# Attention's row maxima and softmax sums turned by 32x32 transposes on VectorE instead of through TensorE

### Which function is being tuned?

```python
def _L0_xattn_ref(memory, query, b, seq_len):
    Q = _split_heads(query, NUM_HEADS) * dh ** (-0.5)
    logits = jnp.einsum('bhqd,bhkd->bhqk', Q, Kh) + b
    logits = logits + MASK_VALUE * (1.0 - valid)[:, None, None, :]
    weights = jax.nn.softmax(logits, axis=-1)
    out = jnp.einsum('bhqk,bhkd->bhqd', weights, Vh)
...
x = x + jnp.tanh(g_xattn[0]) * _L0_xattn_ref(ctx_2048, _layernorm(x, axis=-1), L0_xattn_b, itok_Bx1_68_817)
x = x + jnp.tanh(g_ffn[0]) * _L0_ffn_ref(_layernorm(x, axis=-1), ...)
x = x + jnp.tanh(g_xattn[1]) * _L1_xattn_ref(ctx_2048, _layernorm(x, axis=-1), mask_BxS2_ik0, L1_xattn_b)
x = x + jnp.tanh(g_ffn[1]) * _L1_ffn_ref(_layernorm(x, axis=-1), L1_ffn_w_gate, L1_ffn_w_up, L1_ffn_w_down)
```

### What does the change do?

The maxima are turned by a 32x32 transpose on VectorE into `mx_rows` (partition 32i + c holds row c of the tokens of block i), and go to `qs` in four DMAs of 128 tokens for each group. For that, block `j` of the scores takes the tokens j, j + 4, j + 8, ... instead of 128 tokens in sequence. The product with ones is made for 32 partitions (one `i`) at a time, its columns ordered by head, `j` and token, and goes straight to one of the three banks of the scores; VectorE turns the result by a 32x32 transpose and takes the reciprocal of each 32nd column. The gate is multiplied in with the scaling of the values. Each of the two gaps has 12 slots instead of 14, the sums and the turning back are one slot earlier, and so are the jobs that follow a phase. The loads of `x` for the queries are three slots apart from the third sequence on.

```diff
@@ -52,7 +52,7 @@
 
-GAPS = 14, 14
+GAPS = 12, 12
 FIRST_SLOT, PREP_SLOT, FOLD_SLOT, FOLD_END = -30, -8, 4, 15
@@ -89,12 +89,10 @@
                     self.v[s + 4 * g + LAG_B + 1 + j] = ph, g, j
-                self.x[s + 4 * g + 4, 0] = "maxT", ph, g
                 self.put(self.sp_end, s + 4 * g + 4, "max_rows", ph, g)
                 end = s + 4 * g + LAG_B + 5
-                self.x[end, 1] = "sums", ph, g
-                self.put(self.d, end + 1, "sumT", ph, g)
-                self.put(self.d, end + 1, "back", ph, g)
+                self.put(self.d, end, "sums", ph, g)
+                self.put(self.d, end, "back", ph, g)
                 for k in (0, 1):
@@ -156,14 +154,15 @@
             for t in range(T):
-                self.put(self.sp, at + 2 * t - 3 if b else FIRST_SLOT, "x_load", "q0", b, t)
-                done = self.query(at + (2 if b else 1) * t, ph, t, "q0")
+                step = 3 if b > 1 else 2 if b else 1
+                self.put(self.sp, at + step * t - 3 if b else FIRST_SLOT, "x_load", "q0", b, t)
+                done = self.query(at + step * t, ph, t, "q0")
             assert done <= s - 5, (ph, done, s)
         for g in range(G):
             self.put(self.sp, s + 4 * g - 5, "q_rows", ph, g)
             if not layer:
                 self.put(self.sp, s + 4 * g - 5, "k_bias", b, g)
-        end = s + 4 * (G - 1) + LAG_B + 7 + 4 * (ph == 1)
+        end = s + 4 * (G - 1) + LAG_B + 6 + 4 * (ph == 1)
         for t in range(T):
@@ -243,9 +242,10 @@
     o_sb = sb("o_sb", [P, T, D], F32)
-    sums = sb("sums", [P, S], F32)
+    totals = sb("totals", [P, S], F32)
     nmax = sb("nmax", [P, 2, 16], F32)
-    mx = sb("mx", [P, 7 * T + P], F32R)
+    mx = sb("mx", [P, T, 32], F32R)
+    mx_rows = sb("mx_rows", [P, P], F32)
     rows = sb("rows", [P, S], F32R)
@@ -370,7 +370,7 @@
                 K = ROWS_BIAS if last else ROWS_QK
-                done = nc.tensor.matmul(d_bank(n), qs[0:K, g, k, P * j:P * j + P], kT[0:K, b % 2, 4 * g + k, :],
+                done = nc.tensor.matmul(d_bank(n), qs[0:K, g, k, j:S:T], kT[0:K, b % 2, 4 * g + k, :],
                                         start=(i == 0), stop=last)
@@ -412,20 +412,7 @@
                 pe.wait_ge(a_free, n - 1)
-            if kind == "maxT":
-                g = what[2]
-                pe.wait_ge(m_step, 2 * group(ph, g) + 2)
-                for j in range(T):
-                    done = nc.tensor.transpose(x_bank[:, P * j:P * j + P], mx[:, 8 * j:8 * j + P].bitcast(F32), ident[:, :])
-            elif kind == "sums":
-                g, hs = what[2], heads_of(ph)
-                pe.wait_ge(acc_step, plan.ADD["add", ph, g, 1, hs // 2 - 1] + 1)
-                for k in (0, 1):
-                    for h in range(hs):
-                        c = h if hs == 4 else 2 * k + h
-                        done = nc.tensor.matmul(x_bank[32 * c:32 * c + 32, :], ones[:, :], acc[:, k, h, :],
-                                                start=(hs == 2 or k == 0), stop=(hs == 2 or k == 1))
-            elif kind == "qT":
+            if kind == "qT":
                 t = what[2]
@@ -455,12 +442,15 @@
 
-        def sums_back(ph, g):
-            n = plan.D["sumT", ph, g]
-            taken(pe, ("sums", ph, g))
+        def sums(ph, g):
+            n, hs = plan.D["sums", ph, g], heads_of(ph)
+            pe.wait_ge(acc_step, plan.ADD["add", ph, g, 1, hs // 2 - 1] + 1)
             pe.wait_ge(d_free, n - 2)
-            for j in range(T):
-                done = nc.tensor.transpose(d_bank(n)[:, P * j:P * j + P], sums[:, P * j:P * j + P], ident[:, :])
+            for k in (0, 1):
+                both = acc[:, k, 0:hs, :].rearrange("p h (j i a) -> p i h j a", j=T, i=4)
+                for i in range(4):
+                    done = nc.tensor.matmul(d_bank(n)[32 * i:32 * i + 32, 0:P * hs].rearrange("p (h j a) -> p h j a", h=hs, j=T),
+                                            ones[:, :], both[:, i], start=(k == 0), stop=(k == 1))
             done.then_inc(d_full, 1)
@@ -492,7 +482,7 @@
 
-        return 16 * sum(heads_of(i) for i in range(ph + 1))
+        return 64 * (ph + 1)
 
@@ -521,19 +511,7 @@
             filled(act, what)
-            if kind == "maxT":
-                k = group(ph, what[2])
-                if k:
-                    was = divmod(k - 1, G)
-                    act.wait_ge(m_in[was[1]], max_rows(was[0]))
-                done = nc.scalar.activation(rows[0:8, :], x_bank[0:8, :], ACT.Copy)
-            elif kind == "sums":
-                k = group(ph, what[2])
-                if k:
-                    was = divmod(k - 1, G)
-                    act.wait_ge(d_full, plan.D["sumT", was[0], was[1]] + 1)
-                done = nc.scalar.activation(sums[:, :], x_bank, ACT.Copy)
-            elif kind == "qT":
+            if kind == "qT":
                 q_place_free(act, ph, what[2])
@@ -606,45 +584,38 @@
             if k:
+                dve.wait_ge(m_step, 3 * k)
+            nc.vector.tensor_copy(mx[:, :, 0:hs], values).then_inc(m_step, 1)
+            dve.wait_ge(m_step, 3 * k + 1)
+            nc.vector.tensor_tensor(mx[:, :, hs:2 * hs], values, mx[:, :, 0:hs].bitcast(F32), ALU.subtract).then_inc(m_step, 1)
+            dve.wait_ge(m_step, 3 * k + 2)
+            if k:
                 was = divmod(k - 1, G)
-                filled(dve, ("maxT", was[0], was[1]))
-            parts = mx[:, 0:8 * T].rearrange("p (t c) -> p t c", t=T)
-            nc.vector.tensor_copy(parts[:, :, 0:2 * hs:2], values).then_inc(m_step, 1)
-            dve.wait_ge(m_step, 2 * k + 1)
-            nc.vector.tensor_tensor(parts[:, :, 1:2 * hs:2], values, parts[:, :, 0:2 * hs:2].bitcast(F32),
-                                    ALU.subtract).then_inc(m_step, 1)
+                dve.wait_ge(m_in[was[1]], max_rows(was[0]))
+            nc.vector.transpose(mx_rows[:, :].rearrange("p (a j) -> p j a", j=T), mx[:, :, :].bitcast(F32)).then_inc(m_step, 1)
 
         def inverse(ph, g):
-            n, k, hs = plan.D["sumT", ph, g], group(ph, g), heads_of(ph)
-            layer = PHASES[ph][0]
+            n, k, hs = plan.D["sums", ph, g], group(ph, g), heads_of(ph)
             dve.wait_ge(d_full, n + 1)
             if k:
                 was = divmod(k - 1, G)
                 dve.wait_ge(d_free, plan.D["back", was[0], was[1]] + 1)
-            totals = d_bank(n).rearrange("p (t c r) -> p t c r", t=T, c=4)[:, :, :, 0]
-            inv = rinv[:, 0:T * hs].rearrange("p (t h) -> p t h", h=hs)
-            if hs == 2:
-                nc.vector.tensor_reduce(inv, totals.rearrange("p t (k h) -> p t h k", k=2), AX.X, ALU.add).then_inc(d_free, 1)
-                dve.wait_ge(d_free, n + 1)
-                nc.vector.reciprocal(inv, inv).then_inc(r_step, 1)
-            else:
-                nc.vector.reciprocal(inv, totals).then_inc(d_free, 1)
-                dve.wait_ge(d_free, n + 1)
-                dve.sem_inc(r_step, 1)
-            dve.wait_ge(r_step, 2 * k + 1)
-            nc.vector.tensor_scalar(rinv[:, 0:T * hs], rinv[:, 0:T * hs], gates[:, layer:layer + 1], None,
-                                    ALU.mult).then_inc(r_step, 1)
+            nc.vector.transpose(totals[:, 0:P * hs], d_bank(n)[:, 0:P * hs]).then_inc(d_free, 1)
+            dve.wait_ge(d_free, n + 1)
+            nc.vector.reciprocal(rinv[:, 0:T * hs].rearrange("p (t h) -> p h t", h=hs),
+                                 totals[:, 0:P * hs:32].rearrange("p (h t) -> p h t", h=hs)).then_inc(r_step, 1)
 
         def scaled(ph, g):
             n, k, hs = plan.D["back", ph, g], group(ph, g), heads_of(ph)
+            layer = PHASES[ph][0]
             dve.wait_ge(d_full, n + 1)
-            dve.wait_ge(r_step, 2 * k + 2)
+            dve.wait_ge(r_step, k + 1)
             if ph and g == 0:
                 dve.wait_ge(x_added, T * ph)
-            nc.vector.tensor_tensor(o_sb[:, :, P * g:P * g + P].rearrange("p t (h d) -> p t h d", h=hs),
-                                    d_bank(n).rearrange("p (t h d) -> p t h d", t=T, h=hs),
-                                    rinv[:, 0:T * hs].rearrange("p (t h) -> p t h", h=hs).unsqueeze(3).broadcast_to(
-                                        [P, T, hs, P // hs]), ALU.mult).then_inc(d_free, 1)
+            nc.vector.scalar_tensor_tensor(o_sb[:, :, P * g:P * g + P].rearrange("p t (h d) -> p t h d", h=hs),
+                                           d_bank(n).rearrange("p (t h d) -> p t h d", t=T, h=hs), gates[:, layer:layer + 1],
+                                           rinv[:, 0:T * hs].rearrange("p (t h) -> p t h", h=hs).unsqueeze(3).broadcast_to(
+                                               [P, T, hs, P // hs]), ALU.mult, ALU.mult).then_inc(d_free, 1)
 
@@ -725,7 +696,7 @@
                 was = divmod(group(ph, g) - 1, G)
-                filled(pool, ("sums", was[0], was[1]))
+                pool.wait_ge(d_full, plan.D["sums", was[0], was[1]] + 1)
```

(19 more changed lines are left out.)

### What does the profiler show before the change?

One profiled execution on the slowest core, in us unless ns is written; L12 is line 12 of the kernel. 1 busy time (PEld: TensorE's weight loads), 2 busy tenths in 40 slices (PEclk: granted clock), 3 DMA queues, 4 the chain that ended last, 5 costly groups with the idle time before them and its releaser, 6 DMA issues. The chain is left out here.

```text
span 2407.7 us, 28397 instructions
## 1 busy us (share of the span) xinstructions
PE 2070.9 (86%) x9663; PEld 1342.0 (56%) x9663; DVE 1434.2 (60%) x2184; ACT 1241.8 (52%) x1435; POOL 980.1 (41%) x1002
## 2 busy tenths in 40 slices
PE   2799699998999999989999676999999999049999
PEld 1554354544544544445445335788888777038887
DVE  3456247647556566575564438677656689975554
ACT  2355445646546456456465232222257756975554
POOL 3256545746738557467375343111113357000000
PEclk9999899999999999999999887999999999569999
DMA  7763358656755765665541515557459846945442
GB/s 193 199 136 73 101 142 172 155 139 162 172 142 132 174 155 154 141 174 144 148 120 41 152 35 202 201 193 257 154 192 320 299 152 246 339 155 166 159 151 84
DMA packets 239028, 398.79 MB, mean 166 GB/s; under 512 B 20458, under 2 KB 108666, under 8 KB 238108
## 3 DMA queue, kind: packets, MB, share of 16 engines
q1 hardware_dynamic: 238308, 395.92, 57.1%
q10 hardware_dynamic: 576, 1.05, 0.1%
HBM read 242.92 MB, written 153.21 MB: 165 GB/s over the span
## 5 line engine op out<-in xcount | busy, mean ns | idle before, releaser
L602 DVE TENSOR_REDUCE nmax<-psum 128x1 f32<-128x512 f32 x768 | 500.8, 685 | 390.1 <-PE psum L373 388.3
L731 POOL TENSOR_TENSOR acc<-p 128x1024 f32<-128x1024 f32 x192 | 455.4, 2382 | 235.7 <-PE psum L426 130.0
L510 ACT ACTIVATE p<-psum,key_bias 128x1024 f32<-128x1024 f32 x384 | 414.5, 1112 | 176.1 <-PE psum L389 161.1
L373 PE MATMUL psum<-kT,qs 102*128 102x512 f32 (+1 forms) x1024 | 393.2, 448 | 76.7 <-DVE nmax L602 42.9
L389 PE MATMUL psum<-qs,kT 98*128 98x512 f32 (+1 forms) x1024 | 315.6, 410 | 43.2 <-ACT cq L540 25.5
L373 PEld LDWEIGHTS psum<-kT,qs 102*128 102x128 f32 (+1 forms) x1024 | 193.5, 199 | 235.3 <-DVE nmax L602 129.6
L405 PE MATMUL psum<-p,v 128*32 128x512 f32 (+1 forms) x1536 | 283.7, 626 | 0.4 <-ACT p L510 0.4
L1331 PE MATMUL psum<-x_hl,gate_hl 128*128 128x512 f32 x1152 | 273.6, 396 | 4.9 <-issue 4.9
L1378 PE MATMUL psum<-w_hl,o_hl 128*128 128x512 f32 x1152 | 263.6, 391 | 4.8 <-issue 4.8
L1331 PE MATMUL psum<-x_hl,w_hl 128*128 128x512 f32 x1152 | 265.1, 392 | 1.2 <-ACT ev L1403 1.2
L389 PEld LDWEIGHTS psum<-qs,kT 98*128 98x128 f32 (+1 forms) x1024 | 190.8, 194 | 109.8 <-ACT cq L540 32.9
(11 more groups left out here) (137 smaller groups left out, 2470.8 us busy)
## 6 DMA issues: line engine op xcount, KB each, us to landing
qs<-q_parts SPq DMA_DIRECT2D x192, 256.0 KB
raw_up<-up SPq DMA_DIRECT2D x90, 512.0 KB, 4.5
q_parts<-cq SPq DMA_DIRECT2D x122, 256.0 KB, 3.1
kT<-k_parts SPq DMA_DIRECT2D x96, 256.0 KB
gate<-ev SPq DMA_DIRECT2D x48, 512.0 KB, 3.3
work<-gate SPq DMA_DIRECT2D x48, 512.0 KB, 6.0
up<-ev SPq DMA_DIRECT2D x48, 512.0 KB, 3.2
x<-in_x SPq DMA_DIRECT2D x64, 256.0 KB, 5.3
```

The source lines that it names most:

```text
L373: done = nc.tensor.matmul(d_bank(n), qs[0:K, g, k, P * j:P * j + P], kT[0:K, b % 2, 4 * g + k, :], start=(i == 0), stop=last)
L510: nc.scalar.activation(p[:, m % P_RING, 2 * pr:2 * pr + 2, :], pair(n), ACT.Exp, bias=key_bias[:, layer, b, kc:kc + 1]).then_inc(a_free, 1)
L602: nc.vector.tensor_reduce(nmax[:, group(ph, g) % 2, col:col + 1], d_bank(n), AX.X, ALU.max).then_inc(d_free, 1)
L731: nc.gpsimd.tensor_tensor(acc[:, k, hs, :], p[:, m % P_RING, hs, :], p[:, (m + 1) % P_RING, hs, :], ALU.add).then_inc(acc_step, 1)
```

### How long did it take before?

| what | value |
|---|---|
| time, median of 3 runs | 2413.77 us (2411.94 to 2414.85) |
| profiled execution, its own time | 2409.46 us |
| span of the profile | 2407.7 us |
| busy: TensorE, VectorE, ScalarE, GpSimd | 86%, 60%, 52%, 41% of the span |
| maxima of the scores, VectorE, L602 | x768, mean 685 ns |
| scores `S`, TensorE, L373 | x1024, mean 448 ns |
| their weight load, L373 | x1024, mean 199 ns |
| turned scores `ST`, TensorE, L389 | x1024, mean 410 ns |
| exponential, ScalarE, L510 | x384, mean 1112 ns |
| sum of two blocks, GpSimd, L731 | x192, mean 2382 ns |

### What did the forecast say?

TensorE was taken to bound the stretch where the change acts. The terms 82 - 13 - 10 + 5 gave a gain of 64 us, so 2350 us was forecast, with a range of 2315 to 2392 us.

### Did it help?

New time over old: 0.9843, so faster.

The changed kernel takes 2376.24 us (median of 4 runs, 2371.68 to 2380.93) beside 2414.31 us of the kernel before, run next to it: a ratio of 0.9843, with a 95% interval of 0.9817 to 0.9869. That is 38 us faster; 64 were forecast, and the time lies in the range.

What follows compares the result with a forecast made beforehand.

Steps and rivals of the forecast that it cites:

- 82 us of TensorE work: Four transposes of maxima and four of sums leave TensorE per group of heads: 1.28 us a group, 82 us for 64.
- Work taken from TensorE shortens the time nearly by itself: From 600 to 900 us TensorE is busy 278.33 of 300 us, so removed work should shorten the time almost fully.
- VectorE's added work costs 13 us: VectorE gains 0.3 to 0.8 us a group beside score banks; a third reaching TensorE costs 0.2 us, 13 us in all.
- Two slots fewer in each gap give back 5 us: In the two gaps, chains of latency, the two slots taken from each give back perhaps 5 us.
- 10 us of the gain are lost where TensorE already waits, mainly in the gaps: Some 10 us more of the gain is lost where TensorE already waits, mainly in the two latency-bound gaps.
- The rival, the stepped weight load: Scores' weight load at four-element step: at three times 0.2 us it costs 150 us, ending near 2500 us; slower 0.08.

### Why the prediction held in its time and failed in its steps

The time, 2376.2 us, was inside the stated range of 2315 to 2392 us, and 38 us were gained where 64 had been forecast, because TensorE's work is worth much in this kernel. With eight idle transposes a group put back on TensorE, and everything else of the change kept, the kernel took 2430.5 us, a ratio of 1.0077 for 0.9843: the removed work is worth 56 us (47 to 66). **That work is the cause of the gain.** The rest of the change, by the same run, costs 19 us (1.0077 of the kernel before). The forecast had put this rest at 18 us (13 for VectorE, 10 in old waits, 5 back from the gaps), but that it came near is luck: it consists of other things, as shown below. The miss in the sum is the removed work.

**"82 us of TensorE work" was 56.** The step took busy time for time. The four transposes of the maxima were booked at 0.66 us a group and those of the sums at 0.62, but a record of a matmul runs to its modelled end; the next work starts sooner. Eight of them held TensorE 0.96 us when put back, which is 61 us for 64 groups, and 56 us were measured. The Trainium skill (TensorE: Matmul & The Clock Gate, "Single matmul latency" and "Back-to-back issue gap") tells the same two lengths apart, latency with the drain and distance of starts; the trace agrees, with records of 270 to 290 ns for transposes that start about 0.12 us apart.

**"Work taken from TensorE shortens the time nearly by itself" held for that work, but the change as a whole cost time in the steady phases.** The middle 950 us, from the first maximum of layer 1 to the first one of its seventh sequence, with 48 of the 64 groups, became only 9 us shorter (949.7 to 940.6 us). This is not because less work is worth less there: with the work put back it took 985.4 us, so that the removed work is worth 45 us in it, 0.93 a group. What else came with the change costs 36 us there, the same 985.4 beside 949.7 us. (These are single profiled executions, and that of the kernel with the work put back ran 9 us above its median, so both figures may be some 9 us too high.) The forecast had no such term.

It is not more idle time of TensorE either, which fell from 77.7 to 65.9 us in the middle; it is work done at a lower clock, and 16 us of longer weight loads, which turned into idle time when they were taken away. The granted clock fell from 0.97 to 0.94 in the middle and from 0.94 to 0.87 in one phase of layer 0. At 0.03 of 945 us the clock alone stands for an estimated 28 us (19 to 38 with the rounding), most of what is missing; this sum is an account, not an experiment. The clock fell where TensorE had paused: behind a pause of 2.28 us it was 0.50 for the next 6.3 us, and the longest waits of the scores for a free bank went from 1.7 to 4.3 us. The Trainium skill (the same page, "HAM oscillation — how this bites in real kernels") describes a clock that falls in waits and makes the following work slower; the trace agrees, as the dips lie in layer 0's phases, where the pauses are, while layer 1's phase, busy 78.2 of 80.9 us, was granted 1.00. Nor does the removed work make these pauses, as if a faster TensorE only ran sooner into them: with the work put back the scores waited for VectorE 46.5 us in 18 pieces of up to 4.3 us (42.0 us, 18 and 4.3 without it), and the clock was 0.93.

The largest single piece was found by moving one kind of job, the size of the normalised result, two slots later in VectorE's order. VectorE does its jobs in order, and in the changed kernel it stood up to 3.3 us in front of this one for a normalisation of ScalarE, while all three banks held scores and TensorE paused. With no work changed, the kernel took 2339.8 us, a ratio of 0.9699 and 35 us less than the changed kernel, and the scores' waits for VectorE in the middle fell from 42.0 to 14.5 us. **So the main loss in the changed kernel is the place of one job in VectorE's order: VectorE waits, TensorE pauses behind it, and works at the lower clock afterwards.** VectorE's wait was there before (17.5 us in the middle, 21.7 after), but TensorE's pause behind it was 1.6 us then and mostly 4.2 us in the changed kernel, with the removed work put back or without. It is not the only loss. With the jobs at their old places VectorE's wait was 1.2 us, and yet the middle took 935.8 us; and pauses of 2.3 us at the start of layer 0's phases stayed with the work put back, at the old places and with the one job moved (1.7 us in the kernel before). There VectorE does not wait: from 656.2 to 660.0 us it was busy with the sums, the scaling and the feed-forward result ahead of the maxima. With maxima over half the keys this pause was still 2.0 us.

**"VectorE's added work costs 13 us" is not what was lost.** The durations came near the forecast or above it: 717, 448 and 423 ns for 0.7, 0.35 and 0.2 to 0.3 us, and 751 ns where 692 to 1045 were allowed. But with maxima over half the keys, 196 us less for VectorE, the time stayed (ratio 0.9844). The weight loads of the scores did wait longer for VectorE, 145.0 us for 99.3 between 350 and 1250 us, but by the order of its jobs and not by their amount.

**"Two slots fewer in each gap give back 5 us" and "10 us of the gain are lost where TensorE already waits, mainly in the gaps" failed.** The two gaps became 14 and 11 us shorter, and with the stretches around them gave 29 of the 38 us. Not by the slots: with 14 slots the starts behind them moved by under 1 us. The chain through the feed-forward part sets a gap's length, and it ran closer because the removed jobs had left their places in the plan; with those kept empty the gaps were 62 and 60 us again. The forecast had looked only at TensorE's instructions and not at what a static plan puts into freed places. The same move filled layer 1's phases (72.6 to 80.9 us), so the whole effect of the places is small: at the old places the ratio was 0.9882, with an interval (0.9831 to 0.9934) that holds 0.9843.

**The rival, the stepped weight load, did not come.** It had been priced at three times its length, which would have made the kernel slower; it took 1.57 times (199 to 313 ns), less than the matmul it hides behind. In the kernel before it cost 5 us (1 to 8), and without it the changed kernel's ratio was 0.9839. The Trainium skill (SBUF — State Buffer, "Door 1: The DMA port swizzle") states that SBUF is read in lines of 16 bytes and that each access on a new line costs more; a step of four fp32 elements is one line for each, and the longer load agrees. The same passage gives four fp32 elements as a stride that is still free; here a step of four was not.

Open is how the loss divides into the pauses themselves and the clock after them, since no run changed one without the other; what is missing in the middle beside the one job; and how much the kernel before, in which VectorE waits at the same job, would gain from moving it, which was not run.

### What carries over to other kernels?

Price work removed from a pipelined engine by the distance between starts, not by its busy time. Then price what comes with the removal: in a statically planned kernel other jobs move into the freed places. Look for the longest waits of the engine that frees the buffers, and ask what that engine stands for: one job's place in VectorE's order was worth 35 us here, more than half of the 56 us of the removed work, while half of VectorE's maxima were worth nothing. And put removed work back alone, as idle work, before blaming its absence for a lower clock or longer waits.

### What did the hardware show that was not expected?

TensorE's clock did not follow its amount of work. With the plain weight loads its busy time in the middle stretch fell from 874.7 to 859.0 us, the granted clock from 0.94 to 0.93, and the stretch did not get shorter; with 45 us of work put back there the clock was 0.93 too. In the kernel before, the clock was 0.50 for 3.4 us right behind a pause of 1.67 us (at 677.7 us). A weight load of 128 fp32r columns at a step of four elements takes 313 ns for 199 in sequence. A 32x32 transpose on VectorE of 128x512 fp32 from PSUM takes 717 ns, and of 128x128 with its output at a step of four elements 423 ns.
